# Moving gated products, centring, key folding and per-tile softmax between engines in the last two stages of a two-layer transformer kernel

## The chip, the cores and the metric

The kernel runs on the 8 cores of one Trainium2 chip, four cores to a die. Each core works on 4 of the 32 sequences (256 rows of x); there is no exchange between cores. The metric is the device time in microseconds of the slowest core. In what follows PE is TensorE, PEld its weight loads, DVE VectorE, ACT ScalarE, POOL GpSimd, SP SyncE.

## The reference

Two layers, each an attention and a feed-forward network (FFN), on x of 32 x 64 x 256:

```python
x = x + _L0_xattn_ref(_layernorm(x), ctx_2048, Wq, bq, Wkv, bkv, Wp, bp)   # fake-quantised, all 2048 keys
x = x + _L0_ffn_ref(_layernorm(x), w1, g1, w2, g2, w3, g3)                 # ternary weights, 8-bit activations
x = x + _L1_xattn_ref(_layernorm(x), ctx_2048, itok, W_kvc, W_dq, W_uq, W_qr, W_uk, W_kr, W_uv, W_o)
x = x + _L1_ffn_ref(_layernorm(x), w_gate_up, w_proj)                      # ternary by groups of 64

# in _L0_ffn_ref
swish = silu(_linear_bit(x, w1, g1)); x_v = _linear_bit(x, w2, g2)
return _linear_bit(swish * x_v, w3, g3)        # _linear_bit: rmsnorm times g, rounded to 8 bits by the row's largest value
# in _L1_xattn_ref, 16 heads
kv_c = kv @ W_kvc; q_c = q @ W_dq                                           # latents of 64 and 96
scores = (q_nope . k_nope + q_rope . k_rope) * scale                        # q_nope = q_c @ W_uq, k_nope = kv_c @ W_uk
attn = softmax(where(mask, scores, NEG)); out = (attn @ v) @ W_o            # v = kv_c @ W_uv
```

## The kernel before

All code is written engine by engine: in each stage every engine has its own function, and it carries out its instructions in the order in which they are written, waiting on semaphores. A stage ends when all engines have ended their functions.

There are four stages. Up to 163.98 us: keys, values and queries of the first attention (`l0_keys_values`), then that attention (`l0_attention`). The middle stage, `l0_project_ffn` (L1101), runs to 210.05 us: it divides the attention's output by its sums (L1237), transposes it and multiplies by Wp (L1348), adds it to x (L1246), and computes the first FFN in two tiles of 128 rows: row statistics, x times the gains g1 and g2 (L1254, tile `f_xg`), largest values, rounding by ACT (L1183), transposes, the products with w1 and w2 (L1373) in four halves, silu on ACT (L1193), the product of the two (L1281, tile `f_h`), times g3 (L1283, `f_hg`), largest value (L1285), the inverse scale (L1289), rounding, transposes, the product with w3 (L1402), the addition to x (L1304), and for the second attention statistics of x, centring (L1310, `f_xc`), transposes and the product with w_dq (L1417), whose rows are scaled by the root (L1314), transposed and copied as `qc` (L1317).

Beside that chain the middle stage does work for later: POOL makes the last FFN's weights ternary in six groups of 128 x 1024 (`round_groups` L669, `detour` L680; six instructions each, L674 to L685), for which DVE gives sums and scales (`group_sums` L652, `group_scales` L659); PE transposes the groups (`turn_groups`) and ACT moves them (`move_groups`). PE also folds W_uq with W_uk (`fold_queries`, tile `wqk`) and W_uv with W_o (`fold_values`, `wvo`). Products without use, `keep_warm` (L892), fill PE's gaps in four places (6, 6, 6 and 4).

The last stage, `l1_attention_ffn` (L1427), makes for each head the rotated queries (L1687, times a table on DVE, L1558) and the latent ones (L1691, moved by ACT), for all 256 rows at once and four heads to a round; then for each of four sequences `b` the scores, two products per head (L1703, L1704), the mask (L1564), the row's top (L1566), the subtraction of it (L1570 on DVE for the first and last sequence, L1668 on POOL for the two others), exp on ACT, sum and inverse (L1574, L1576), and the probabilities (L1675 on POOL for three sequences, L1581 on DVE for the last). After these come transposes, the products with v and the folded output (L1724), the addition (L1591), row statistics, and the last FFN: x cut into three bf16 parts (L1599 makes the last part), gate and up (L1743), silu, product, transposes, projection (L1761) and the last addition (L1639).

## Time and profile before

| | us |
|---|---|
| median of 3 runs | 274.76 |
| lowest and highest | 274.54, 276.6 |
| profiled execution, its own time | 275.73 |
| its span on core 0, the slowest | 274.0 |

The profile is of core 0 in one execution; its times count from the span's start. A row of a timeline gives start, duration, engine, line, operation, output <- inputs and shapes, and in brackets how long the engine was idle before it and who released it. Rows that group instructions give the busy time in all and the mean of one in ns.

### The profile page before, as it was taken

The page shows a single profiled execution, that of the slowest core. Times are in us where ns is not written, and L with a number is a line of the kernel's source. Part 1 is how long each engine was busy: PE and PEld are TensorE (multiplying, and loading weights), DVE is VectorE, ACT ScalarE, POOL GpSimd, SP SyncE. Part 2 cuts the span into 40 slices and gives each one's busy share as a digit, 9 for nine tenths or more (in the row PEclk, how much of TensorE's full clock was granted, in tenths as well). Part 3 has the DMA queues.
Part 4 walks back from the last instruction along what each step waited for, and adds up shares of the span by engine and source line. Part 5 has one row for each costly group of instructions (what it writes and reads, how often), then busy time and mean ns, then how long its engine had stood idle before and what let it go on. Part 6 is the DMA issues. An engine that isn't in the chain of part 4 may idle for free. (4 is left out here: it accounts for less than half of the span.)

```text
span 274.0 us, 5030 instructions; the slowest of 8 cores (269.6 to 274.0 us)
## 1 busy us (share of the span) xinstructions
PE 206.8 (76%) x1945; PEld 137.5 (50%) x1945; DVE 220.2 (80%) x445; ACT 173.3 (63%) x207; POOL 164.2 (60%) x115
## 2 busy tenths in 40 slices
PE   3589998846559766776676598765648999798795
PEld 3465685544225443343343475522426889464474
DVE  1668589795998999999999967959997449847685
ACT  3307859879698999999989952695511153444410
POOL 7006536601356887997996759587493995797000
PEclk9999999979997999999999977997995799999999
DMA  3999200000999950000000003000000000000001
GB/s 85 279 263 320 51 1 0 2 0 26 136 140 257 244 221 7 2 0 2 0 2 1 4 2 115 0 2 0 0 0 4 0 0 5 0 0 2 0 0 38
DMA packets 9908, 15.15 MB, mean 55 GB/s; under 512 B 1341, under 2 KB 7549, under 8 KB 9662
## 3 DMA queue, kind: packets, MB, share of 16 engines
q1 hardware_dynamic: 7550, 13.28, 17.0%
q0 software_dynamic: 2336, 1.57, 4.8%
q8 instruction: 15, 0.25, 0.4%
q14 instruction: 7, 0.06, 0.1%
HBM read 16.16 MB, written 0.26 MB: 60 GB/s over the span
## 5 line engine op out<-in xcount | busy, mean ns | idle before, releaser
L1020 DVE TENSOR_SCALAR_CACHE_REDUCE neg_scores<-ps_s,neg_q_step 128x1024 f32<-128x1024 f32 x64 | 80.2, 1280 | 2.7 <-PE ps_s L967 2.7
L1088 POOL TENSOR_SCALAR probsT<-words 128x2048 bf16<-128x2048 uint8 x31 | 58.5, 1897 | 21.1 <-ACT words L943 13.2
L1049 ACT ACTIVATE probs<-neg_scores,exp_bias 128x2048 uint8<-128x2048 f32 x32 | 63.8, 1996 | 2.5 <-DVE exp_bias L1025 2.5
L967 PE MATMUL ps_s<-kT,qT 128*128 128x512 bf16 x128 | 36.1, 387 | 7.1 <-DVE neg_scores L1020 5.2
L977 PE MATMUL ps_w<-ident,probs 128*128 128x128 bf16 x244 | 19.3, 223 | 17.2 <-DVE words L941 10.0
L977 PEld LDWEIGHTS ps_w<-ident,probs 128*128 128x128 bf16 x244 | 14.9, 99 | 30.1 <-issue 25.9
L527 POOL TENSOR_TENSOR rest<-kf,parts 128x1024 f32<-128x1024 f32 x4 | 8.5, 2128 | 23.7 <-ACT parts L442 23.7
L943 ACT ACTIVATE words<-ps_w 128x1024 uint16<-128x1024 uint16 x20 | 20.3, 1016 | 3.2 <-PE ps_w L977 3.2
L342 PE MATMUL ps_k<-w_qkv,condT 128*128 128x256 f32 x64 | 18.1, 417 | 4.8 <-DMA condT<-in_condT 4.6
L674 POOL TENSOR_TENSOR g_hat<-g_w,g_inv 128x1024 bf16<-128x1024 bf16 x6 | 11.4, 1901 | 16.6 <-issue 9.5
L991 PE MATMUL ps_o<-v_int,probsT 128*128 128x16 bf16 x512 | 17.7, 170 | 4.3 <-POOL probsT L1088 2.3
L967 PEld LDWEIGHTS ps_s<-kT,qT 128*128 128x128 bf16 x128 | 9.1, 97 | 20.5 <-DVE neg_scores L1020 15.4
L991 PEld LDWEIGHTS ps_o<-v_int,probsT 128*128 128x128 bf16 x512 | 16.2, 97 | 5.2 <-POOL probsT L1088 3.0
L342 PEld LDWEIGHTS ps_k<-w_qkv,condT 128*128 128x128 f32 x64 | 12.1, 210 | 9.1 <-DMA w_qkv<-in_W_k 4.8
L373 PE MATMUL ps_v<-condT,w_qkv 128*128 128x512 f32 x32 | 14.5, 595 | 0.0
L684 POOL TENSOR_TENSOR g_hat<-g_hat,g_w 128x1024 bf16<-128x1024 bf16 x6 | 13.6, 2266 | 0.4
L685 POOL TENSOR_TENSOR g_w<-g_w,g_hat 128x1024 bf16<-128x1024 bf16 x6 | 13.5, 2242 | 0.5
L394 PE MATMUL ps_t<-ident,parts 128*128 128x128 bf16 x128 | 9.4, 240 | 5.5 <-DVE kT L579 4.5
L394 PEld LDWEIGHTS ps_t<-ident,parts 128*128 128x128 bf16 x128 | 8.7, 109 | 6.8 <-DVE kT L579 4.9
L1491 ACT ACTIVATE a_qn<-ps_aq 128x512 f32<-128x512 f32 x4 | 2.4, 597 | 15.0 <-PE ps_aq L1691 15.0
L677 POOL TENSOR_TENSOR g_hat<-g_hat,g_scale 128x1024 bf16<-128x1024 bf16 x6 | 11.4, 1899 | 0.5
L529 POOL TENSOR_TENSOR parts<-rest,parts 128x1024 bf16<-128x1024 f32 x4 | 8.5, 2131 | 5.2 <-ACT parts L446 5.2
(296 smaller groups left out, 506.6 us busy)
## 6 DMA issues: line engine op xcount, KB each, us to landing
w_o<-in_W_oH SPq DMA_DIRECT2D x1, 2048.0 KB, 24.0
condT<-in_condT SPq DMA_DIRECT2D x3, 512.0 KB, 9.7
w<-in_L_ffn_w1T SPq DMA_DIRECT2D x1, 1024.0 KB, 13.4
w<-in_L_ffn_w2T SPq DMA_DIRECT2D x1, 1024.0 KB, 14.8
w<-in_L_ffn_w3T SPq DMA_DIRECT2D x1, 1024.0 KB, 18.1
g_w<-in_L_ffn_w_gate_up POOLq DMA_DIRECT2D x1, 1024.0 KB, 15.0
...
```

The costliest lines, as they stand in the source:

```text
L342: pe.matmul(ps_k[:, i, :], condT[:, b, tok], w[:, b, D:2 * D], start=(b == 0), stop=False)
L373: last = pe.matmul(ps_v[n % 2][:], w[:, b, 2 * D + c * P:2 * D + (c + 1) * P], condT[:, b, j * 512:(j + 1) * 512], start=(b == 0), stop=(b ...
L394: last = pe.transpose(ps_t[i % TURNED][:, a, :], rows[:, a, :], k.ident16[:])
L684: link(pool.tensor_tensor(hat, hat, w, ALU.subtract))
L685: pool.tensor_tensor(w, w, hat, ALU.add).then_inc(k.g_made, 1)
L943: eng.activation(to, source, ACT.Copy).then_inc(words_by_act, 1)
L967: last = pe.matmul(ps_s[m % SLOTS][:, j * 512:(j + 1) * 512], k.qT[:, t, h % 2, h // 2, :], k.kT[:, h // 2, cols], start=True, stop=True)
L977: last = pe.transpose(to, rows[:, b * P:(b + 1) * P], k.ident16[:])
L991: last = pe.matmul(k.ps_o[:, n * HD0:(n + 1) * HD0], probsT[:, n % BUFS, b, r, :], k.v_int[:, b, r, h * HD0:(h + 1) * HD0], start=(b + r = ...
L1020: vec.tensor_scalar(neg[:, n % NEGS, c * HALF:(c + 1) * HALF], ps_s[m % SLOTS][:], k.neg_q_step[:, t, h:h + 1], None, ALU.mult, ALU.min, a ...
L1049: act.activation(probs[:, n % BUFS, :], neg[:, n % NEGS, :], ACT.Exp, bias=bias[:, n % BUFS:n % BUFS + 1], scale=-1.0, accum_out=k.expsum[ ...
L1088: pool.tensor_scalar(probsT[:, n % BUFS], flat(words[:, n % WORD_BUFS]).bitcast(U8).rearrange("p (b n r) -> p b r n", r=2, n=P), 1.0, 0.0, ...
```

## The change

In the middle stage:

- DVE's sums and scales of weight groups 2 and 3 leave the front of the stage; group 2 is done between the second and the third `f_h`, groups 3 to 5 in the last stage. Sums go to PSUM.
- The gains g1 and g2 are loaded one stage earlier, and ACT copies them to PSUM (`ps_gains`), from where the product with x reads them.
- The product with g3 goes from DVE to POOL, in four halves; DVE takes four half maxima and joins them. POOL stops in the midst of groups 1 and 2 (`ternary_groups`, `scale_groups`, `detour` are called apart).
- The centring of x for the second attention goes from DVE to ACT; DVE goes on to the root directly.
- `wqk` is laid out for keys: each sequence's keys are folded with it (`fold_keys`, tile `kk`), in four parts over three pairs of PSUM banks; three parts are moved by ACT, one by DVE.
- One of four `fold_values` stays at the front, not three. `keep_warm` is called with 3 and 3 at the front and no more after.

In the last stage:

- Rotated queries are made for 128 rows and four heads at a time (`rotate`), the first tile's before the second's; the scores of the latent part are one product per half of the heads, with `kk` (`score_latent`). The latent queries and their moves are gone.
- DVE does all four subtractions, with tops in PSUM, and the probabilities of two sequences, with sums in PSUM; POOL does the probabilities of two.
- POOL's groups 3, 4 and 5 follow one another behind that; the transposes and moves of groups 3 to 5 stand later in PE's and ACT's order.

The lines that carry this (line numbers of the new file differ from the profile's):

```diff
-            group_sums(k, vec, 2, 4)
-            group_scales(k, vec, 2, 4)
...
                 link(vec.scalar_tensor_tensor(xg[:, t].rearrange("p j b n -> p j (b n)"), k.x[:, t, :].unsqueeze(1).to_broadcast(shape),
-                                              norm["mv"][:, t, 0:1], gains[:], ALU.subtract, ALU.mult))
+                                              norm["mv"][:, t, 0:1], ps_gains, ALU.subtract, ALU.mult))
...
-                vec.wait_ge(h_ready, 2 * t + 2)
-                vec.tensor_tensor(hg[:, t], flat(h[:, t]), gain3[:], ALU.mult).then_inc(hg_ready, 1)
-                vec.wait_ge(hg_ready, t + 1)
-                link(vec.tensor_reduce(hmax[:, t:t + 1], hg[:, t], AX.X, ALU.max, apply_absolute_value=True))
+                    if n == 1:
+                        group_sums(k, vec, 2, 3, to=ps_sums)
+                        group_scales(k, vec, 2, 3, sums=ps_sums)
+            for t in range(NT):
+                for j in range(2):
+                    vec.wait_ge(hg_ready, 2 * t + j + 1)
+                    link(vec.tensor_reduce(hmax2[:, t, j:j + 1], hg[:, t, j * N2:(j + 1) * N2], AX.X, ALU.max, apply_absolute_value=True))
+                link(vec.tensor_scalar(hmax[:, cols[t]], hmax2[:, t, 0:1], hmax2[:, t, 1:2], None, ALU.max))
...
+            move_keys_by_vec(k, vec, 1, ps_kk[KEYS_TO[1]])
...
-                vec.tensor_scalar(flat(xc[:, t]), k.x[:, t, :], k.norm2["mv"][:, t, 0:1], None, ALU.subtract).then_inc(centred, 1)
+                vec.tensor_scalar(minus_mean[:, cols[t]], k.norm2["mv"][:, t, 0:1], -1.0, None, ALU.mult).then_inc(mean_ready, 1)
...
+            def centre(t):
+                act.wait_ge(mean_ready, t + 1)
+                act.activation(flat(xc[:, t]), k.x[:, t, :], ACT.Identity, bias=minus_mean[:, t:t + 1]).then_inc(centred, 1)
...
+                pool.tensor_tensor(hg[:, t, j * N2:(j + 1) * N2], h[:, t, j], gain3[:, j * N2:(j + 1) * N2], ALU.mult).then_inc(hg_ready, 1)
...
+def fold_keys(k, pe, a, to):
+
+    for i in range(2):
+        for r in range(2):
+            half = slice(r * KVC, (r + 1) * KVC)
+            last = pe.matmul(to[r][0:QC, i, :], k.wqk[half, 2 * a + i, :], k.kvT[half, r, :], start=True, stop=True)
+    last.then_inc(k.kk_made, 1)
...
+            def score_latent(b):
+                keys = slice(b * S, (b + 1) * S)
+                for r in range(2):
+                    pe.matmul(ps_s[b][r * S:(r + 1) * S], k.qc[:, keys], k.kk[:, r, :, keys], start=True, stop=False)
```

The order of each engine's instructions shows three places. DVE in the middle stage, from the first `f_h` to the inverse scale; before:

```order
L1281 SCALAR_TENSOR_TENSOR f_h<-ps_fh,f_level,f_sil 128x512 x2
L1283 TENSOR_TENSOR f_hg<-f_h,gain 128x1024
L1285 TENSOR_REDUCE f_hmax<-f_hg 128x1
L1281 SCALAR_TENSOR_TENSOR f_h<-ps_fh,f_level,f_sil 128x512 x2
L1283 TENSOR_TENSOR f_hg<-f_h,gain 128x1024
L1285 TENSOR_REDUCE f_hmax<-f_hg 128x1
L1287 TENSOR_SCALAR f_hstep<-f_hmax,f_hfloor 128x1 x2
L1289 RECIPROCAL f_hinv<-f_hstep 128x1 x2
```

and now, from the second `f_h` on (`ps_ft` holds the group's sums):

```order
L668 TENSOR_REDUCE ps_ft<-g_w 128x16
L678 TENSOR_SCALAR ps_ft<-ps_ft 128x16
L679 TENSOR_SCALAR g_scale<-ps_ft 128x16
L680 RECIPROCAL g_inv<-g_scale 128x16
L1360 SCALAR_TENSOR_TENSOR f_h<-ps_fh,f_level,f_sil 128x512 x2
L1367 TENSOR_REDUCE f_hmax<-f_hg 128x1 x2
L1368 TENSOR_SCALAR f_hmax<-f_hmax 128x1
L1367 TENSOR_REDUCE f_hmax<-f_hg 128x1 x2
L1368 TENSOR_SCALAR f_hmax<-f_hmax 128x1
L1370 TENSOR_SCALAR f_hstep<-f_hmax,f_hfloor 128x1 x2
L1372 RECIPROCAL f_hinv<-f_hstep 128x1 x2
```

The products with g3 are gone from DVE, the sum of a group stands between the `f_h`, and the maxima come after the last `f_h`. ACT in the middle stage, from the copies of the attention's columns to the first silu; before (`wqk`, `wvo`: folded weights):

```order
L1172 ACTIVATE attn_cols<-ps_ft,v_step 128x2x128 x2
L861 ACTIVATE wqk<-ps_fh 96x512 x2
L1178 ACTIVATE f_floor<-var_ln 128x1
L877 ACTIVATE wvo<-ps_fh 128x512 x3
L1183 ACTIVATE f_rounded<-f_xg,consts,f_inv 128x256 x2
L1178 ACTIVATE f_floor<-var_ln 128x1
L1187 ACTIVATE f_qT<-ps_ft,consts 128x512
L1206 ACT_TABLE_LOAD
```

and now:

```order
L1238 ACTIVATE attn_cols<-ps_ft,v_step 128x2x128 x2
L1270 ACTIVATE ps_o<-gains 128x512
L1242 ACTIVATE f_floor<-var_ln 128x1
L893 ACTIVATE wqk<-ps_fh 128x384 x2
L1247 ACTIVATE f_rounded<-f_xg,consts,f_inv 128x256 x2
L934 ACTIVATE wvo<-ps_fh 128x512
L1251 ACTIVATE f_qT<-ps_ft,consts 128x512
L1242 ACTIVATE f_floor<-var_ln 128x1
L1279 ACT_TABLE_LOAD
```

Two moves of `wvo` went behind, one stands after the rounding, the first root stands ahead of the moves, and the gains' copy is new. PE in the last stage, from its start to the first transposes of probabilities, now:

```order
L1792 MATMUL ps_aq<-qc,wqr 128x128 x16
L1798 MATMUL ps_as<-kk,qc 64x512 x4
L1805 MATMUL ps_as<-kT,a_qr 64x64 x32
L1792 MATMUL ps_aq<-qc,wqr 128x128 x4
L1792 MATMUL ps_ax<-qc,wqr 128x128 x4
L1792 MATMUL ps_aq<-qc,wqr 128x128 x4
L1792 MATMUL ps_ax<-qc,wqr 128x128 x4
L1798 MATMUL ps_aq<-kk,qc 64x512 x4
L1805 MATMUL ps_aq<-kT,a_qr 64x64 x32
L1817 MATMUL ps_ap<-ident,a_probs 128x128 x4
```

Before, 16 products of 256 columns (L1687) and 8 more (L1691) stood ahead of the first score.

## Rows read from the trace of the kernel before

**Rows 1.** The page's first line.

```profile
span 274.0 us, 5030 instructions; the slowest of 8 cores (269.6 to 274.0 us)
```

**Rows 2.** DVE groups by form, 164 to 274: busy us, mean ns | idle before.

```profile
L1558 DVE TENSOR_TENSOR a_qr<-ps_aq,q_tab 128x512 f32<-128x512 f32 x8 | 5.5, 684 | 5.7 <-PE ps_aq L1687 5.7
L1283 DVE TENSOR_TENSOR f_hg<-f_h,gain 128x1024 f32<-128x1024 f32 x2 | 5.5, 2730 | 0.1
L1310 DVE TENSOR_SCALAR f_xc<-x,mv_ln 128x256 f32<-128x256 f32 x2 | 4.0, 2031 | 0.0
...
L1581 DVE TENSOR_TENSOR a_probs<-a_ex,a_total 128x512 f32<-128x512 f32 x1 | 2.4, 2442 | 0.0
L1285 DVE TENSOR_REDUCE f_hmax<-f_hg 128x1 f32<-128x1024 f32 x2 | 2.4, 1220 | 0.1
L656 DVE TENSOR_REDUCE g_inv<-g_w 128x16 f32<-128x1024 bf16 x2 | 2.4, 1214 | 0.3 <-PEq L1166 0.3
```

**Rows 3.** POOL groups by form, 164 to 274.

```profile
L1675 POOL TENSOR_TENSOR a_probs<-a_ex,a_total 128x512 f32<-128x512 f32 x3 | 3.1, 1043 | 1.6 <-DVE a_total L1576 1.6
```

**Rows 4.** Timeline, 164 to 181: start us, us, engine, line, what.

```profile
168.32 1.99 PE L1348 MATMUL ps_fh<-wp,attn_cols 128*128 128x256 f32 x8 [0.93 <-ACT attn_cols L1172]
...
170.16 0.42 DVE L1246 TENSOR_TENSOR x<-ps_fh,x 128x256 f32<-128x256 f32 x1 [1.32 <-DMA gain<-in_L_ffn_g]
...
171.62 1.27 DVE L1254 SCALAR_TENSOR_TENSOR f_xg<-x,mv_ln,gains 128x512 f32<-128x512 f32 x1
...
172.94 2.89 PE L871 MATMUL ps_fh<-w_o,uvT 128*64 128x256 f32 x24
...
176.34 0.74 DVE L1254 SCALAR_TENSOR_TENSOR f_xg<-x,mv_ln,gains 128x512 f32<-128x512 f32 x1
176.37 1.08 ACT L1183 ACTIVATE f_rounded<-f_xg,consts,f_inv 128x256 f32<-128x256 f32 x2
...
179.12 1.90 POOL L674 TENSOR_TENSOR g_hat<-g_w,g_inv 128x1024 bf16<-128x1024 bf16 x1 [4.25 <-issue]
...
180.37 0.67 ACT L1193 ACTIVATE f_sil<-ps_fh,f_level 128x512 f32<-128x512 f32 x1
```

**Rows 5.** Timeline, 187 to 194, DVE.

```profile
187.63 1.41 DVE L1281 SCALAR_TENSOR_TENSOR f_h<-ps_fh,f_level,f_sil 128x512 f32<-128x512 f32 x2
...
193.26 0.22 DVE L1289 RECIPROCAL f_hinv<-f_hstep 128x1 f32<-128x1 f32 x2
```

**Rows 6.** Timeline, 196 to 210, DVE and PE.

```profile
196.26 0.69 DVE L1299 COPY f_hT<-ps_fh 128x1024 bf16<-128x1024 bf16 x1
...
205.40 2.02 PE L1417 MATMUL ps_fh<-w_dq,f_xcT 128*128 128x96 f32 x8 [0.24 <-ACT f_xcT L1227]
...
207.21 1.91 PE L892 MATMUL ps_ft<-tern,ident 128*128 128x512 bf16 x4
...
209.59 0.42 DVE L1317 COPY qc<-ps_fh 96x256 f32<-96x256 f32 x1 [0.95 <-PE ps_fh L1422]
```

**Rows 7.** Windows: stretch, length, busy us (x) of PE, PEld, DVE, ACT, POOL, then PE's granted clock.

```profile
210.20:215.60 5.40, 5.29 (x14) 4.13 (x15) 3.54 (x6) 0.00 (x0) 5.05 (x4) 0.52 0.01 3
215.60:224.00 8.40, 8.40 (x49) 7.19 (x48) 4.15 (x6) 2.74 (x5) 8.02 (x5) 1.00 0.00 0
```

**Rows 8.** Timeline of the last stage.

```profile
210.31 3.75 PE L1687 MATMUL ps_aq<-qc,wqr 96*128 96x256 f32 x8 [0.76 <-PEq L1166]
...
226.03 0.69 DVE L1564 SCALAR_TENSOR_TENSOR a_sm<-ps_as,mask 128x512 f32<-128x512 f32 x1 [2.23 <-PE ps_as L1704]
...
236.90 2.44 DVE L1581 TENSOR_TENSOR a_probs<-a_ex,a_total 128x512 f32<-128x512 f32 x1
...
241.95 0.42 DVE L1591 TENSOR_TENSOR x<-ps_as,x 128x256 f32<-128x256 f32 x1 [2.61 <-PE ps_as L1724]
...
248.24 2.89 PE L1743 MATMUL ps_aq<-wguT,h_parts 128*128 128x512 bf16 x12
...
271.32 0.48 DVE L1639 SCALAR_TENSOR_TENSOR x<-ps_as,h_rms,x 128x256 f32<-128x256 f32 x1
```

More of the change, by code:

```diff
@@ L105, in vec_chain, with pool_chain, link @@
     return link
+def pool_chain(k, pool):
+    def link(*several):
+        for ins in several:
+            k.pool_count += 1
+            ins.then_inc(k.pool_steps, 1)
+        pool.wait_ge(k.pool_steps, k.pool_count)
+    return link
 def rsqrt(vec, link, y, v, tmp):
@@ L790, in load @@
             sp.dma_start(dst[:], k.ins[name]).then_inc(k.vo_loaded, DMA)
+        for dst, name in ((k.gains[:, 0, :], "L0_ffn_g1"), (k.gains[:, 1, :], "L0_ffn_g2")):
+            sp.dma_start(dst, k.ins[name].partition_broadcast(P)).then_inc(k.gains_loaded, DMA)
     def clear(self, pool):
@@ L853, in fold_queries @@
     pe.wait_ge(k.qk_loaded, 3 * DMA)
-    for h in range(H1 // 2):
-        last = pe.matmul(to[:, h, :], k.uqT[:, j * (H1 // 2) + h, :], k.ukT[:, j * (H1 // 2) + h, :], start=True, stop=True)
+    for n in range(H1 // 2):
+        p, r = divmod(n, 2)
+        h = j * (H1 // 2) + n
+        last = pe.matmul(to[r * KVC:(r + 1) * KVC, p, :], k.ukT[:, h, :], k.uqT[:, h, :], start=True, stop=True)
     last.then_inc(k.qk_made, 1)
@@ L1172, in _ @@
                 act.activation(cols[:, :, b, :], ps_cols[:, :, b, :], ACT.Copy, scale=k.v_step[:, b:b + 1]).then_inc(cols_ready, 1)
-            for j in range(2):
-                move_queries(k, act, j, ps_qk[j])
             def root(t):
@@ L1213, in _ @@
             silu(3)
+            act.activation(k.unused[:], k.ones[:, 0:1], ACT.Sqrt)
             square(1)
@@ L1351, in _ @@
                 fold_queries(k, pe, j, ps_qk[j])
-            for a in range(EARLY_FOLDS):
-                fold_values(k, pe, a, ps_vo[a % 2])
             pe.wait_ge(k.tern_ready, NW)
@@ L1488, in _ @@
         def _(act):
-            for g in range(G):
-                act.wait_ge(q_made, 3 * g + 3)
-                act.activation(qn[:, 2 * g:2 * (g + 1), :], ps_q[2][:], ACT.Copy).then_inc(nope_ready, 1)
-                if g == 1:
-                    move_groups(k, act, 2, ps_g4[0])
+            act.activation(k.unused[:], k.ones[:, 0:1], ACT.Exp)
             def exp(b):
@@ L1583, in _ @@
-            shift(0)
-            for b in range(BO):
-                if b + 1 < BO:
-                    shift(b + 1)
-                divide(b)
+                link(vec.tensor_reduce(totals[b], ex[:, b], AX.X, ALU.add))
+                inverse = vec.reciprocal(totals[b], totals[b])
+                if b < 2:
+                    inverse.then_inc(inverse_ready, 1)
+                else:
+                    link(inverse)
+                    vec.tensor_tensor(probs[:, b], ex[:, b], totals[b].unsqueeze(2).to_broadcast([P, HP, S]), ALU.mult).then_inc(probs_by_vec, 1)
@@ new lines, in _ @@
+            group_sums(k, vec, 3, 4, to=ps_sums[0])
+            rope(0)
+            rope(1)
+            group_scales(k, vec, 3, 4, sums=ps_sums[0])
+            rope(2)
+            rope(3)
+            group_sums(k, vec, 4, 5, to=ps_sums[1])
+            group_scales(k, vec, 4, 5, sums=ps_sums[1])
+            shift(0)
+            rope(4)
+            shift(1)
+            rope(5)
+            divide(0)
+            rope(6)
+            rope(7)
+            divide(1)
+            shift(2)
@@ L1589, in add @@
+            shift(3)
+            divide(2)
+            divide(3)
+            vec.wait_ge(probs_by_vec, 1)
+            group_sums(k, vec, 5, NR, to=ps_last_sums)
+            group_scales(k, vec, 5, NR, sums=ps_last_sums)
             def add(t):
@@ L1762, in project_h @@
                 last.then_inc(h_projected, 1)
-            for b in range(BO):
-                score(b)
-                if b == 1:
-                    turn_groups(k, pe, 3, ps_g4[1])
+            for n in range(G):
+                rotate(n)
+            score_latent(0)
+            score_latent(1)
+            score(0)
+            score(1)
+            for n in range(G, 2 * G):
+                rotate(n)
+            score_latent(2)
+            score_latent(3)
+            score(2)
+            score(3)
             turn_probs(0)
@@ L1788, in _ @@
             turn_h(0)
-            for n in range(2, 2 * NT):
-                gate_up(n)
-                turn_h(n - 1)
+            gate_up(2)
+            turn_groups(k, pe, 4, ps_g4[1])
+            turn_h(1)
+            gate_up(3)
+            pe.wait_ge(hT_ready, 2)
+            turn_groups(k, pe, 5, ps_g4[1])
+            turn_h(2)
+            pe.wait_ge(k.g_moved, NR)
             project_h(0)
```

295 lines of the change are left out of this document (166 added, 129 removed).

## The prediction

> **What bounds the kernel now.** I read the page's head first: the profiled execution's span is 274.0 us on core 0, and the other cores end up to 4.4 us earlier [rows 1]. Its own time is 275.73 us, 0.97 above the median of the three runs, so the sum below is made against 275.73 and 0.97 is taken off at the end. In the first two stages (up to 163.98 us) the diff adds only two loads of gains, at the end of SP's queue, where nothing waits for them, so I split the rest by its stages: middle 163.98 to 210.05, last 210.31 to the end.
>
> Then the groups of VectorE (DVE) instructions, to see which cost more than their size. The rotation L1558 reads one operand from PSUM and one from SBUF and takes 684 ns each of eight times, with GpSimd (POOL) busy 8.02 of 8.40 us in that stretch [rows 7]. L1283 has twice the elements, both operands in SBUF, and takes 2730 where 1.37 would do; L1310 should take a fraction of its 2031; L1581, of L1558's size, takes 2442 [rows 2]. The timeline shows the same line both ways: L1254 takes 1.27 us while POOL works and 0.74 in the 4.25 us in which it sits idle [rows 4]. So: a DVE instruction that reads or writes SBUF alone in these forms waits for POOL's current one, and one with an operand in PSUM doesn't. The reader should see that each such wait lies on the chain of the middle stage, where nearly every step is DVE, then ScalarE (ACT), then TensorE (PE).
>
> The third view is the granted clock: in 210.2 to 215.6 PE ran at 0.52, that is nearly all at 1.2 GHz, after a stretch with few matmuls; from 215.6 at 1.00, 2.4 GHz [rows 7].
>
> **The change, middle stage.** Times are on the clock of the trace; I walk the new order with durations of the old rows.
>
> A1, start to the first gated half (silu(0), L1193). Before, DVE sums and scales two weight groups, and its residual addition L1246 starts at 170.16, where it waited 1.32 for a DMA of gains, although the projection L1348 had its first half ready near 169.3 [rows 4]. The group work goes, the gains are loaded a stage earlier, and three of six warming matmuls go ahead of the transposes (1.91 for four at 1.2 GHz [rows 6]; three come back behind them, beside ACT's copies): L1348 starts near 167.4, the addition near 168.5, 1.7 earlier. L1254 reads its gains from PSUM: 0.5 less. ACT starts rounding at 176.37 before, behind three moves of folded values; now two query moves stand there and the rounding starts near 172.7. From there the order of ACT (one move, rows, root, table load) leads to silu(0) near 176.95 instead of 180.37: **-3.4**. The new copy of the gains to PSUM stands on ACT in front of the first root; it ends near 167.9, ahead of the variance at 170.0, so it costs nothing, and would cost its 0.6 if L1348 came earlier than that.
>
> A2, to the last h (L1281). Between the second and third h, DVE does L1283 and the maximum L1285: 2.73 + 1.22. In their place stand one group's sum and its three small steps: 1.21 + 0.7 [rows 2]. **-2.0**: the last h ends near 183.6 instead of 189.04 [rows 5].
>
> A3, to the inverse scale (L1289, 193.26). The product with g3 moves to POOL in four halves of 1.04 each, the price of L1675 [rows 3], behind POOL's rounding of group 1, which ends near 178.7, just when h(0) is ready. DVE keeps four half-sized maxima in a row, 4 x 0.69, and two small joins. 187.5 less 183.6 is 3.9 against 4.2: **-0.4**. ACT's table load for the root now lies beside these maxima. POOL costs 1.04 where an unhindered DVE would take 0.69; the Trainium skill (GPSIMD Engine Reference, section 4.1) says that a two-input elementwise operation is about twice as slow on GpSimd as on VectorE. By that rule a half would be 1.37, the last product 0.3 later, and the time 263.3 instead of 263.0; I keep the row.
>
> A4, to the statistics of x: the same chain, but two copies of keys (0.69 each) stand on DVE between L1299 and the addition, beside a projection of 1.1. **+0.3.**
>
> A5, to the product with w_dq (L1417, 205.40). L1310 takes 4.06 for two instructions on DVE [rows 2], and the root's chain stands behind it. Now ACT centres (two, some 0.55 each, after two one-column steps) and DVE goes straight to the root. Centring, transposes, one move of 0.6 and L1417's 2.02 give 4.6 from the statistics to the scaling against 7.3: **-2.7**. The keys' folding on PE (two of four) must fit in front of the transposes: as 64-row products they should run in pairs, since L871 ran 24 in 2.89, 0.12 each, where L1348 needs 0.25 [rows 4]. In a row they cost about 1.0 more here.
>
> A6: four warming matmuls took 1.91 at 1.2 GHz in front of the last transposes [rows 6]; they go: **-0.9**, so qc is copied near 200.4 instead of 209.59.
>
> Middle stage: -3.4 - 2.0 - 0.4 + 0.3 - 2.7 - 0.9 = **-9.1**.
>
> **Last stage**, in time from its first instruction (210.31 before [rows 8]).
>
> B1, first softmax step. Before 226.03, so 15.7 in: all query products of both tiles, and the latent ones that now no longer exist, stand ahead of it, the first of them at the lower clock. Now PE needs four rotations, two latent products and a score; DVE needs two group sums, their small steps and four rotations: 2 x 1.21 + 2 x 1.0 + 4 x 0.68 = 7.1, and is the later one. PE's price for a 128-column pass isn't in the trace. L1687's eight 256-column passes took 3.75 at 1.2 GHz [rows 8], 0.23 each at 2.4; half the columns is 0.12 below, 0.23 above if loading a new weight each time is what counts. I take 0.12, as weights load beside matmuls in all those rows: 32 passes are 3.8. At 0.23 the first softmax step would come 3.7 later.
>
> B2, to the last probability: before 236.90 + 2.44, so 29.0. DVE now does all four shifts (three of 0.69 and gaps, 2.1) with tops in PSUM, four rotations (0.7), two short divisions (0.95) and two long (1.65): 8.4 + 2.8 + 1.9 + 3.3 = 16.4, with 0.6 of waits 24.2. POOL's two shifts and one of its three probability products move to DVE, but free of waits: the 2.44 becomes 0.69.
>
> B3, to the addition L1591: the last group's sum and scales (2.1) stand ahead on DVE, 26.3; PE's projection ends near 25.1. Before 31.6: **-5.4**.
>
> B4, addition to gate_up (L1743): 6.3 before, 6.3 after; the second half of a projection ends near 32.5.
>
> B5, to the last addition (271.32, 61.0 in). Before 23.1. POOL is released later but its group 5 is needed much later, since its transposes move behind the gating; two moves of 1.0 by ACT now stand between PE's products: 23.8. **+0.7.**
>
> Last stage -4.7. Sum: 275.73 - 9.1 - 4.7 = 261.9. Two allowances: the start of the last stage at 1.2 GHz again on the slowest core (2.6 us, at even odds 1.3), and a second wait of L1599's kind, which keeps two SBUF operands while POOL is now busy to the 42nd microsecond (0.8). 264.0 in the profile's own time; less 0.97, **263.0**.
>
> **Rivals.**
> The last stage keeps its length. PE pays 0.23 for a rotation's pass and the latent products don't pair: 64 passes at 0.11 more are 7, some 4.7 of it on the way, and B is zero: 267.7. For it: each rotation has new weights for half the columns. Against: the PE rows at 2.4 GHz show weights hidden.
>
> The operand in PSUM doesn't help: shifts and long divisions still wait for POOL, up to 1.75 each as in L1581. Six of them at half of that are 5.3, the two L1254 0.5: 268.8. Against it stands L1558, eight times at 684 beside a busy POOL.
>
> The slower one: of 22 warming matmuls 6 are left. If PE stays at 1.2 GHz from the transposes of h to the second softmax step, its path there, 6.9 in the middle (transposes 1.6, the FFN's last product 1.9, keys 0.9, L1417 2.0, small ones 0.5) and 7.6 in the last stage, doubles: 263.0 + 14.5 = 277.5. It is slower than before once more than 11.8 of that is at 1.2 GHz. For it: the stretch at 0.52 in rows 7 followed a thin one. Against: keys, folded values and transposes now fill the place of the warming matmuls. The Trainium skill (TensorE: Matmul & The Clock Gate, Part 1) says that the throttled clock is the default and that only activity releases it; by that rule this rival hangs on the filling work alone.
>
> **How the numbers follow.** My forecast 0.67; length kept 0.2; PSUM no help 0.07; clock 0.04; some mishap that leaves the time within 1% 0.02. One per cent (2.7 us) is about what a measurement of this kernel tells from no change. Faster by more: 0.67 + 0.2 + nearly all of 0.07 = 0.93; the same 0.03; slower 0.04. The range: 263.0 less both allowances and 1.9 for pairs that save more than I took gives 259; upwards it takes in the first two rivals and reaches 270.
>
> **What would show it.** Right: no DVE instruction but L1599's successor above its size; centring on ACT; the last stage starting near 201; first softmax step 7 to 9 in; last probability near 24; PE at 1.00 through most of 190 to 201. Wrong: rotations at 0.2 a pass; POOL's products with g3 late against h; ACT's moves holding the centring; a clock near 0.5 in both stages.

## The result, and the profile after

The changed kernel takes 266.81 us (median of 4 runs, 265.95 to 267.46), beside 275.68 for the kernel before in the same session: a ratio of 0.967, with a 95% interval of 0.963 to 0.972, that is 8.9 us less. The prediction said 263.0, ratio 0.957: the direction and the range held, and the gain was 2.9 us smaller than forecast. In some executions, whatever the kernel, the cores of a die run at a lower clock and the time is some per cent longer; the ratios leave such executions out, while the medians given for experiments 6 and 7 contain some.

The profiled execution took 267.15 us in its own time; its slowest core is now core 7, not core 0. First the page's first line, which answers to [rows 1]:

```profile
span 265.1 us, 4884 instructions; the slowest of 8 cores (261.3 to 265.1 us)
```

and, of the view by cores, the spans and mean granted clocks of cores 0 and 7:

```profile
core 0: 261.3 us, clock 0.948
...
core 7: 265.1 us, clock 0.942
```

The forms that answer to [rows 2, 3], 166 to the end (busy us, mean ns | idle before):

```profile
L1367 DVE TENSOR_REDUCE f_hmax<-f_hg 128x1 f32<-128x512 f32 x4 | 2.7, 684 | 0.1
L1711 DVE TENSOR_TENSOR h_parts<-h_rest,h_parts 128x256 bf16<-128x256 f32 x2 | 2.1, 1032 | 1.0 <-ACT h_parts L1625 1.0
L1333 DVE SCALAR_TENSOR_TENSOR f_xg<-x,mv_ln,ps_o 128x512 f32<-128x512 f32 x2 | 1.5, 739 | 0.0
L1665 DVE TENSOR_TENSOR a_sm<-a_sm,ps_as 128x512 f32<-128x512 f32 x2 | 1.4, 687 | 0.1
...
L1675 DVE TENSOR_TENSOR a_probs<-a_ex,ps_aq 128x512 f32<-128x512 f32 x2 | 1.4, 686 | 0.1
...
L1410 POOL TENSOR_TENSOR f_hg<-f_h,gain 128x512 f32<-128x512 f32 x4 | 5.0, 1270 | 0.6 <-DVE f_h L1360 0.4
```

Everything that the change gave an operand in PSUM runs at its size: 0.69 for subtraction (L1665) and long division (L1675), where L1581 took 2442 ns; 0.74 for both products with x (L1333). Of the forms that waited, only L1711, the old L1599, still has two operands in SBUF and a mean of more than twice its size (1032 ns, for 425 without the wait in experiment 9), as the prediction's second allowance had it.

The middle stage, timeline (answers to [rows 4 to 6]; the stage starts at 166.0 on this core, 163.98 on core 0 before):

```profile
177.39 0.67 ACT L1257 ACTIVATE f_sil<-ps_fh,f_level 128x512 f32<-128x512 f32 x1
...
184.27 0.75 DVE L1360 SCALAR_TENSOR_TENSOR f_h<-ps_fh,f_level,f_sil 128x512 f32<-128x512 f32 x1 [0.95 <-ACT f_sil L1257]
...
188.68 0.22 DVE L1372 RECIPROCAL f_hinv<-f_hstep 128x1 f32<-128x1 f32 x2
...
199.67 0.54 DVE L1397 TENSOR_SCALAR f_qc_rows<-ps_fh,rstd 128x96 f32<-128x96 f32 x2 [0.53 <-PE ps_fh L1513]
```

And the last stage, whose first instruction is at 202.16 (answers to [rows 8]):

```profile
202.16 6.86 PE L1792 MATMUL ps_aq<-qc,wqr 96*128 96x128 f32 x32 [1.59 <-PEq L1232]
...
211.87 0.69 DVE L1662 SCALAR_TENSOR_TENSOR a_sm<-ps_as,mask 128x512 f32<-128x512 f32 x1 [0.27 <-PE ps_as L1805]
...
217.32 1.16 PE L1792 MATMUL ps_ax<-qc,wqr 96*128 96x128 f32 x8 [1.49 <-DVE a_qr L1656]
218.41 3.33 PE L1798 MATMUL ps_aq<-kk,qc 96*64 96x512 f32 x8
...
222.99 0.69 DVE L1662 SCALAR_TENSOR_TENSOR a_sm<-ps_aq,mask 128x512 f32<-128x512 f32 x1 [2.92 <-PE ps_aq L1805]
...
232.10 0.36 DVE L1703 TENSOR_TENSOR x<-ps_as,x 128x256 f32<-128x256 f32 x1
...
239.18 2.97 PE L1847 MATMUL ps_aq<-wguT,h_parts 128*128 128x512 bf16 x13
...
262.51 0.48 DVE L1751 SCALAR_TENSOR_TENSOR x<-ps_as,h_rms,x 128x256 f32<-128x256 f32 x1
```

The reader should see two things here that the forecast did not have. The 32 passes of rotations take 6.86, 0.21 each, while eight passes of the same form at 217.32 take 1.16. And PE stands idle for 1.49 in front of the fourth rotation of the second tile, after which its eight latent passes take 3.33; DVE then waits 2.92 for the scores. The windows (same columns as [rows 7]) give the granted clock:

```profile
200.00:202.00 2.00, 0.54 (x2) 0.25 (x2) 0.63 (x2) 0.85 (x1) 1.55 (x2) 0.93 0.02 4
202.00:204.00 2.00, 1.84 (x9) 1.87 (x9) 1.23 (x1) 1.49 (x2) 1.85 (x1) 0.50 0.04 8
...
210.00:212.00 2.00, 2.00 (x51) 1.43 (x47) 1.62 (x5) 0.00 (x0) 1.83 (x3) 1.00 0.00 0
...
216.00:218.00 2.00, 0.68 (x6) 0.69 (x7) 1.97 (x4) 0.63 (x1) 0.00 (x0) 1.00 0.00 0
...
220.00:222.00 2.00, 2.00 (x16) 0.78 (x14) 0.08 (x1) 0.00 (x0) 1.84 (x2) 0.50 0.00 0
```

Twice PE goes thin (0.54 busy of 2.00, then 0.68) and falls to 1.2 GHz just behind. Before, only core 0 had started its last stage so [rows 7]; core 1 of the kernel before did the same L1687 as in [rows 8] at 2.4 GHz, behind its warming products:

```profile
208.43 1.72 PE L892 MATMUL ps_ft<-tern,ident 128*128 128x512 bf16 x4
...
211.13 1.97 PE L1687 MATMUL ps_aq<-qc,wqr 96*128 96x256 f32 x8 [0.76 <-PEq L1166]
```

Here are the same places in the timelines of all eight cores. The middle stage counts from its first DVE instruction, the last from its first rotation:

| | before, core 0 | before, other cores | predicted | after |
|---|---|---|---|---|
| first silu | 16.4 | 14.9 to 17.3 | 13.0 | 11.4 to 12.6 |
| inverse scale | 29.3 | 25.4 to 29.3 | 23.5 | 22.6 to 23.0 |
| copy of qc | 45.6 | 43.0 to 45.7 | 36.5 | 34.5 to 35.8 |
| start of the last stage | 46.3 | 43.7 to 46.4 | 37.2 | 36.0 to 36.5 |
| first softmax step, in the last stage | 15.7 | 13.2 | 7.1 | 8.3 (four cores), 9.7 to 9.8 (three), 6.8 (one) |
| third one | 20.2 | 17.7 | | 19.4 to 20.9 |
| first addition (L1591, L1703) | 31.6 | 29.1 | 26.3 | 28.5 to 28.6 (five), 30.0 (three) |
| last addition | 61.0 | 58.5 | 56.4 | 58.9 to 59.1 (five), 60.3 to 60.5 (three) |

The gain lies in the middle stage (9.9 us on core 0, 7.3 to 10.4 on the others). The last stage, where 4.7 were promised, is not shorter than it was on seven of eight cores (58.9 to 60.5 to its last addition, for 58.5); only beside core 0's 61.0 it gained. The four cores at 8.3 are those with their first silu at 12.6, the others have it at 11.4, so what a core does in the last stage was set before it.

### The profile page after: what moved, and what is told of

Its sections match the earlier page's. It is cut to its first block and busy times, and to the rows that moved or that the text cites. A ratio compares the mean times of both kernels' runs of the same rounds, so it can differ in the third digit from the quotient of the medians.

```text
span 265.1 us, 4884 instructions; the slowest of 8 cores (261.3 to 265.1 us)
## 1 busy us (share of the span) xinstructions
PE 204.8 (77%) x1865; PEld 134.3 (51%) x1865; DVE 211.6 (80%) x456; ACT 175.7 (66%) x214; POOL 164.6 (62%) x116
## 3 DMA queue, kind: packets, MB, share of 16 engines
q0 software_dynamic: 2336, 1.57, 4.7%
## 5 line engine op out<-in xcount | busy, mean ns | idle before, releaser
L1145 POOL TENSOR_SCALAR probsT<-words 128x2048 bf16<-128x2048 uint8 x31 | 58.5, 1897 | 22.0 <-ACT words L1000 13.2
L1024 PE MATMUL ps_s<-kT,qT 128*128 128x512 bf16 x128 | 38.9, 412 | 6.7 <-DVE neg_scores L1077 4.9
L1034 PEld LDWEIGHTS ps_w<-ident,probs 128*128 128x128 bf16 x244 | 15.2, 101 | 29.3 <-issue 26.1
L354 PE MATMUL ps_k<-w_qkv,condT 128*128 128x256 f32 x64 | 17.5, 407 | 6.0 <-DMA condT<-in_condT 5.8
L354 PEld LDWEIGHTS ps_k<-w_qkv,condT 128*128 128x128 f32 x64 | 11.8, 205 | 10.2 <-issue 7.7
L697 POOL TENSOR_TENSOR g_hat<-g_hat,g_scale 128x1024 bf16<-128x1024 bf16 x6 | 11.4, 1896 | 5.6 <-DVE f_h L1378 4.7
L385 PE MATMUL ps_v<-condT,w_qkv 128*128 128x512 f32 x32 | 14.5, 595 | 0.0
L406 PE MATMUL ps_t<-ident,parts 128*128 128x128 bf16 x128 | 10.1, 249 | 5.5 <-DVE kT L591 4.5
L688 POOL TENSOR_TENSOR g_hat<-g_w,g_inv 128x1024 bf16<-128x1024 bf16 x6 | 11.4, 1900 | 2.6 <-POOLq L1015 2.2
L711 POOL TENSOR_TENSOR g_w<-g_w,g_hat 128x1024 bf16<-128x1024 bf16 x6 | 12.7, 2120 | 0.5
L710 POOL TENSOR_TENSOR g_hat<-g_hat,g_w 128x1024 bf16<-128x1024 bf16 x6 | 12.7, 2122 | 0.4
L406 PEld LDWEIGHTS ps_t<-ident,parts 128*128 128x128 bf16 x128 | 9.3, 114 | 6.8 <-DVE kT L591 4.9
L574 DVE TENSOR_REDUCE ps_small<-ps_k 128x64 f32<-128x1024 f32 x4 | 4.9, 1230 | 9.0 <-PE ps_k L341 9.0
## 6 DMA issues: line engine op xcount, KB each, us to landing
uqT<-in_W_uqT SPq DMA_DIRECT2D x1, 768.0 KB, 10.7
```

Source lines behind the costliest of these rows:

```text
L354: pe.matmul(ps_k[:, i, :], condT[:, b, tok], w[:, b, D:2 * D], start=(b == 0), stop=False)
L385: last = pe.matmul(ps_v[n % 2][:], w[:, b, 2 * D + c * P:2 * D + (c + 1) * P], condT[:, b, j * 512:(j + 1) * 512], start=(b == 0), stop=(b ...
L406: last = pe.transpose(ps_t[i % TURNED][:, a, :], rows[:, a, :], k.ident16[:])
L710: link(pool.tensor_tensor(hat, hat, w, ALU.subtract))
L711: pool.tensor_tensor(w, w, hat, ALU.add).then_inc(k.g_made, 1)
L1024: last = pe.matmul(ps_s[m % SLOTS][:, j * 512:(j + 1) * 512], k.qT[:, t, h % 2, h // 2, :], k.kT[:, h // 2, cols], start=True, stop=True)
```

## The experiments

Theory P: the last stage's gain is there, but PE gives it back, once at the stage's start and once at the fourth rotation, by waiting and then running at 1.2 GHz. Theory D: DVE is the later engine there, and PE's waits are its shadow. For the middle stage the steps A2 to A5 were each undone alone. As a control the changed kernel ran once more.

> The changed kernel itself, as a control beside the edits of the same call: 266.8, ratio 0.967 to the kernel before; all theories agree.

It took 266.17 us, ratio 0.966 (0.964 to 0.969), and its eight cores show the same patterns: first softmax step at 6.8, 8.3 or 9.7 to 9.8.

### Experiment 1: the second tile's latent scores ahead of its fourth rotation

```diff
-            for n in range(G, 2 * G):
+            for n in range(G, 2 * G - 1):
                 rotate(n)
             score_latent(2)
             score_latent(3)
+            rotate(2 * G - 1)
```

> The second tile's latent scores are issued ahead of its fourth rotation instead of behind it. Theory P (the last stage lost its gain on PE: PE idles 1.49 in front of the fourth rotation, waiting for DVE, and then runs the latent scores at 1.2 GHz): the idle time goes, the second tile's latent scores take 1.94 instead of 3.33, the third subtraction (DVE, sequence 2) starts 2.2 to 2.9 earlier counted from the stage's start, and the time is 264.2 (263.5 to 265.0). Theory D (DVE is the later of the two here and PE's wait is only its shadow): the third subtraction moves by less than 0.5 and the time is 266.8 within 0.8.

Measured: 265.86 us, ratio 0.965 (0.962 to 0.968). The timeline of its core 0, whose last stage starts at 199.79:

```profile
211.97 1.94 PE L1798 MATMUL ps_aq<-kk,qc 96*64 96x512 f32 x8
213.84 1.16 PE L1792 MATMUL ps_ax<-qc,wqr 96*128 96x128 f32 x8
215.78 2.08 PE L1805 MATMUL ps_aq<-kT,a_qr 128*64 128x64 f32 x64 [0.78 <-DVE a_qr L1656]
...
232.96 1.90 DVE L1711 TENSOR_TENSOR h_parts<-h_rest,h_parts 128x256 bf16<-128x256 f32 x1 [0.48 <-ACT h_parts L1625]
```

The mechanism is that of theory P: latent scores 1.94, third softmax step 2.2 earlier on the cores with the same start (19.4 becomes 17.2), first addition at 26.3. The time is not: it gained some tenths, inside the uncertainty, where 2.6 was expected. The last row says where it went. Everything comes 2.2 earlier, and L1711 now meets a POOL instruction and takes 1.90 where the changed kernel's first one took 0.49: the second tile's addition behind it lies 8.7 after the first one instead of 7.3. The end moves by 1.0 only.

### Experiment 2: products without use in the gap

```diff
-            for n in range(G, 2 * G):
+            for n in range(G, 2 * G - 1):
                 rotate(n)
+            keep_warm(pe, ps_o0[:], k.ident16[:], flat(k.g_w[:, 0])[:, 0:512], 7)
+            rotate(2 * G - 1)
             score_latent(2)
```

> Seven products without use (512 columns, 1.5 us at 2.4 GHz) stand in PE's idle place ahead of the fourth rotation of the second tile; the order is otherwise that of the changed kernel. If the low clock there follows PE's idle time: granted clock 1.00 through the second tile's latent scores, which take 1.94 instead of 3.33, third subtraction 1.4 to 1.7 earlier, time 265.2. If those eight products are dear for another reason (their bank, their weights): 3.3 at a clock of 1.00, and 266.8 or up to 0.5 more.

Measured: 264.43 us, ratio 0.961 (0.958 to 0.963). Core 0:

```profile
214.07 1.68 PE L949 MATMUL ps_ao<-g_w,ident 128*128 128x512 bf16 x7
215.72 1.16 PE L1792 MATMUL ps_ax<-qc,wqr 96*128 96x128 f32 x8
216.81 1.94 PE L1798 MATMUL ps_aq<-kk,qc 96*64 96x512 f32 x8
```

With that idle time filled and PE's order otherwise the same, eight passes take 1.94, and on all eight cores the third softmax step follows the second after 6.8, where it took 8.5 (10.0 on one core) without them. It is the clock, not the bank or the weights; the wait of 1.49 itself is DVE's, since the rotation starts no earlier (15.2 in, as on core 7 of the changed kernel).

### Experiment 3: products without use at the end of the middle stage

```diff
             last.then_inc(qc_made, 1)
+            pe.wait_ge(k.g_moved, 1)
+            warm(3)
...
             last.then_inc(qc_turned, 1)
+            warm(4)
```

> Three products without use stand ahead of the last two transposes of the middle stage and four behind them. If the last stage starts at 1.2 GHz because PE stands nearly idle for the 4 us before: the 32 passes of rotations take 4.2 on all cores instead of 5.4 to 6.9, the first softmax step comes 7.0 to 7.3 in (8.3 to 9.7 before the edit), and the time is 264.6 (264.0 to 265.8). If the low clock comes from elsewhere: the rotations stay at 5.4 to 6.9 and the time is 266.8 to 267.3.

Measured: 266.02 us, ratio 0.965 (0.961 to 0.969). Core 0:

```profile
199.04 0.81 PE L949 MATMUL ps_ft<-tern,ident 128*128 128x512 bf16 x3
...
202.20 3.99 PE L1795 MATMUL ps_aq<-qc,wqr 96*128 96x128 f32 x32 [0.75 <-PEq L1232]
```

The rotations take 3.99 (0.125 a pass, the 0.12 of B1) and the first softmax step is 6.8 in on all eight cores. On six of them the gap at the fourth rotation then passes at 2.4 GHz too, and the last addition is 56.2 in; on the other two the clock falls there (3.68), and the last additions are 58.9 and 60.4 in; on the core with 60.4 the first L1714, the changed kernel's L1711, also takes 2.08. The slowest core sets the time, so the median hardly moves: six of eight cores say what the edit is worth, the time does not.

### Experiment 4: operands back to SBUF

```diff
-                                              norm["mv"][:, t, 0:1], ps_gains, ALU.subtract, ALU.mult))
+                                              norm["mv"][:, t, 0:1], k.gains[:], ALU.subtract, ALU.mult))
...
-    tops = [bank[:, 0:HP] for bank in flat_s]
...
+    top = k.sb("a_top", [P, BO, HP])
...
+    tops = [top[:, b] for b in range(BO)]
```

The sums of the last two sequences go back likewise.

> The tops and sums of the softmax and the gains of the product with x lie in SBUF again; all else is the changed kernel. Theory S (a DVE instruction with SBUF operands alone waits for POOL's current one, and an operand in PSUM spares the wait): the first product with x takes 1.3 instead of 0.74; of the four maxima (0.69), four subtractions (0.69) and two long divisions (0.69) several take 1.2 to 2.4; from the first softmax step to the first addition of the last stage 2 to 5 longer; time 269 to 272. Theory N (where the operand lies does nothing): each keeps its 0.69 to 0.75, and the time is 266.5 within 0.8.

Measured: 269.11 us, ratio 0.974 (0.967 to 0.982). Two stretches of its slowest core, 5; the last row is POOL's:

```profile
170.19 1.42 DVE L1333 SCALAR_TENSOR_TENSOR f_xg<-x,mv_ln,gains 128x512 f32<-128x512 f32 x1
...
212.24 1.31 DVE L1667 TENSOR_TENSOR a_sm<-a_sm,a_top 128x512 f32<-128x512 f32 x1
...
215.51 0.69 DVE L1667 TENSOR_TENSOR a_sm<-a_sm,a_top 128x512 f32<-128x512 f32 x1
...
227.01 0.95 DVE L1667 TENSOR_TENSOR a_sm<-a_sm,a_top 128x512 f32<-128x512 f32 x1
...
228.83 0.69 DVE L1677 TENSOR_TENSOR a_probs<-a_ex,a_total 128x512 f32<-128x512 f32 x1
...
228.95 1.48 POOL L690 TENSOR_SCALAR g_hat<-g_q 128x1024 bf16<-128x1024 int8 x1
```

Theory S holds, at the low end: both products with x wait (1.42 and 1.46 for 0.74), two of four subtractions do (1.31 and 0.95), none of the maxima and neither long division. The long divisions were not spared: each began 0.12 before POOL's next instruction, which then took 1.48 instead of 1.04 and 2.33 instead of 1.90, so here it is POOL that waited. The subtraction at 215.51 found POOL idle. From first softmax step to first addition it is 1.9 longer on cores that start at 8.3 (some 0.9 of it a longer wait of DVE for PE) and 0.5 on those that start at 6.8. The start of the last stage comes 1.1 later (median of the cores). The interval of the time overlaps the control's, so the waits are shown by the rows more than by the time. The price of 5.3 that the second rival put on six waits was too high.

### Experiment 5: the product with g3 back on DVE

```diff
+                vec.tensor_tensor(hg[:, t], flat(h[:, t]), gain3[:], ALU.mult).then_inc(hg_ready, 2)
...
-            for n in range(2 * NT):
-                gain(n)
-            pool.wait_ge(h16_ready, NT)
```

With it one maximum per tile, and POOL's group 1 in one piece.

> The product with g3 goes back to DVE (two of 128x1024 with SBUF operands), with one maximum each, and POOL no longer stops between its groups. Theory M (terms A2 and A3: DVE's own product beside a busy POOL is what was late): each product takes 2.0 to 2.8, the inverse scale comes 2.0 to 3.2 later in the middle stage (23.0 becomes 25 to 26.2), the start of the last stage 1.2 to 3.2 later (POOL no longer ends late there), time 268 to 269.5. Theory Z (DVE was waiting for ACT and PE between the halves anyway): the inverse scale moves by less than 0.7, time within 0.8 of 266.5.

Measured: 269.74 us, ratio 0.977 (0.970 to 0.983). Its slowest core, DVE and then POOL:

```profile
180.91 1.32 DVE L1364 TENSOR_TENSOR f_hg<-f_h,gain 128x1024 f32<-128x1024 f32 x1
...
186.80 2.66 DVE L1364 TENSOR_TENSOR f_hg<-f_h,gain 128x1024 f32<-128x1024 f32 x1
...
181.24 2.74 POOL L697 TENSOR_TENSOR g_hat<-g_hat,g_scale 128x1024 bf16<-128x1024 bf16 x1
```

On seven cores the inverse scale comes at 26.8 instead of 23.0: 3.8, more than the 2.0 to 3.2 of theory M; on the slowest, core 5, whose rows these are, it comes at 24.8, some 2 later than on the cores with the same first silu (11.4). Theory Z falls. The third row shows that the waiting goes both ways: beside the first product it is POOL that takes 2.74 where its instruction needs 1.90. The last stage starts 3.1 later on the seven (39.5 after the middle one, for 36.4). On five of eight cores it then starts at 2.4 GHz and is 2.7 shorter, but not on the slowest one.

### Experiment 6: the centring back on DVE

```diff
-            for t in range(NT):
-                centre(t)
...
-                vec.tensor_scalar(minus_mean[:, cols[t]], k.norm2["mv"][:, t, 0:1], -1.0, None, ALU.mult).then_inc(mean_ready, 1)
+                vec.tensor_scalar(flat(xc[:, t]), k.x[:, t, :], k.norm2["mv"][:, t, 0:1], None, ALU.subtract).then_inc(centred, 1)
```

> The centring of x goes back from ACT to DVE, ahead of the root. Theory M (term A5): the two instructions take 1.5 to 2.1 each beside a busy POOL, the scaling of the rows comes 2.2 to 3.7 later in the middle stage (33.9 becomes 36.1 to 37.6), time 268.7 to 270. Theory Q (PE's folding of keys sets the place of the transposes, so it is no matter who centres): the scaling moves by less than 1, time within 1.0 of 266.5.

Measured: 273.28 us, ratio 0.985 (0.974 to 0.995).

```profile
195.46 3.80 DVE L1391 TENSOR_SCALAR f_xc<-x,mv_ln 128x256 f32<-128x256 f32 x2
...
242.65 2.08 DVE L1709 TENSOR_TENSOR h_parts<-h_rest,h_parts 128x256 bf16<-128x256 f32 x1 [0.48 <-ACT h_parts L1623]
```

The two take 3.80, and the rows are scaled 3.5 later (33.9 becomes 37.4): theory M in its place and size. The last stage starts 2.8 later (median), and by the ratios the edit costs some 5 us, more than the 2.2 to 3.5 of theory M. The rest lies in the last stage, in the clock and in a wait for POOL: on the slowest core, 7, the windows give 0.50 for 200 to 204 and 0.56 for 220 to 224, and on five cores the last stage is 63.4 long to the end of its last addition, where the changed kernel has 59.4 to 61.0. On the same five cores the first L1709 (L1711 in the changed kernel) takes 2.08 to 2.15, where the changed kernel's takes 0.48 to 0.68, and the second addition lies 9.2 to 9.3 behind the first instead of 7.3 to 7.5.

### Experiment 7: POOL's last three instructions moved out of the middle stage

```diff
             detour(k, pool, 1)
-            ternary_groups(k, pool, 2)
...
-            scale_groups(k, pool, 2)
-            detour(k, pool, 2)
+            make_groups(k, pool, 2)
```

> POOL's first three instructions on weight group 2 go from the end of the middle stage to the front of the last one. If POOL's last instruction there holds the stage's end: the last stage starts 0.7 to 0.9 earlier after the copy of qc (1.5 becomes 0.7), and the time is 265.7; group 2 is ready 4 later, which PE's order leaves room for. If ACT's last move of a group holds it: 1.5 becomes 1.2 to 1.4, and the time is 266.3 within 0.6. If POOL's probabilities become late: the first addition of the last stage comes later than 28.6 and the time is 267 or more.

Measured: 267.18 us, ratio 0.965 (0.954 to 0.976); the interval is too wide to tell a time from the control's. First POOL's last instruction in the middle stage of the changed kernel, on core 7, where the last stage starts at 202.16:

```profile
200.59 1.04 POOL L690 TENSOR_SCALAR g_hat<-g_q 128x1024 bf16<-128x1024 int8 x1
```

Then core 0 of this run:

```profile
200.74 3.99 PE L1790 MATMUL ps_aq<-qc,wqr 96*128 96x128 f32 x32 [0.77 <-PEq L1232]
...
214.93 3.68 PE L1796 MATMUL ps_aq<-kk,qc 96*64 96x512 f32 x8
```

POOL did hold the stage's end: the idle time in front of the rotations is 0.77 instead of 1.59, and the stage starts 0.7 to 0.8 after the copy of qc on all eight cores, where the changed kernel has 1.55 on seven. Six of the cores also start at 2.4 GHz, and then lose it at the fourth rotation: 3.68 there, and the first addition is at 28.6 or 28.7, as before.

### Experiment 8: experiments 1 and 3 together

> The useless products at the end of the middle stage and the earlier latent scores of the second tile together; nothing else. Theory C (both halves of the last stage's lost gain are PE at 1.2 GHz, once after the stage's start and once after the wait at the fourth rotation): no core falls to 1.2 GHz in the first 20 us of the last stage; first softmax step 6.8 in and third subtraction 15.7 in on all eight cores, first addition 24.8, last addition's end 56.7 to 57.2; time 262.5 to 263.5. Theory K (the clock falls anyway, only elsewhere): some cores still show a first addition at 26 to 28 and the time is 265 to 266.5.

Measured: 263.50 us, ratio 0.953 (0.947 to 0.958). All eight cores now show the same last stage: first softmax step 6.8, third 15.7, first addition 24.8, last addition 56.5 in. Theory C holds, and theory K falls.

### Experiment 9: the remainder in PSUM

```diff
-                act.activation(parts[:, 1, t], rest[:, t], ACT.Copy).then_inc(mid_ready, 1)
+                act.activation(parts[:, 1, t], ps_hx[:, t], ACT.Copy).then_inc(mid_ready, 1)
...
-                vec.tensor_tensor(rest[:, t], ps_hx[:, t], parts[:, 0, t], ALU.subtract).then_inc(rest_ready, 1)
+                vec.tensor_tensor(ps_hx[:, t], ps_hx[:, t], parts[:, 0, t], ALU.subtract).then_inc(rest_ready, 1)
...
-                vec.tensor_tensor(parts[:, 2, t], rest[:, t], parts[:, 1, t], ALU.subtract).then_inc(parts_ready, 1)
+                vec.tensor_tensor(parts[:, 2, t], ps_hx[:, t], parts[:, 1, t], ALU.subtract).then_inc(parts_ready, 1)
```

> The remainder from which the last FFN cuts its third bf16 part stays in PSUM (written in place) instead of SBUF; all else is the changed kernel. Theory S (an operand in PSUM spares the wait for POOL): both instructions that make the third part take 0.42 to 0.5, where one of the two took 1.57 to 1.58; first gate and up to its end 13.6 becomes 12.6 to 13.6; time 266.0 (265.5 to 266.8). Theory N: one of them keeps 1.5, time 266.5 within 0.6.

Measured: 266.52 us, ratio 0.965 (0.959 to 0.971): no change that can be told.

```profile
L1711 DVE TENSOR_TENSOR h_parts<-ps_ax,h_parts 128x256 bf16<-128x256 f32 x2 | 0.8, 425 | 0.9 <-ACT h_parts L1625 0.9
```

The instruction loses its wait (a mean of 425 ns for 1032). In this order only the second tile's waits, which PE does not need so soon: of 1.1 us, 0.1 to 0.2 reach the end.

### Experiment 10: four edits together

Experiments 1, 3 and 9, and 7 with the rest of group 3 behind the probabilities:

```diff
-            round_groups(k, pool, 3)
+            ternary_groups(k, pool, 3)
             for b in range(2):
...
+            scale_groups(k, pool, 3)
             detour(k, pool, 3)
```

> Four edits together: useless products at the end of the middle stage, second tile's latent scores ahead of its fourth rotation, POOL's start on group 2 moved to the last stage (and the rest of group 3 behind the probabilities), the remainder in PSUM. Theory C with S and POOL as the one that held the stage's end: last stage starts 35.6 after the middle one instead of 36.4, first addition 24.8 in, both third parts at 0.5, last addition's end 55.2 to 56.0; time 260.2 to 261.8. If the clock falls anyway on some core: 263.5 to 265.5.

Measured: 261.66 us (median of 6), ratio 0.947 (0.943 to 0.951): faster than both kernels, by some 5 us than the changed one. Core 0, whose last stage starts at 201.14; one row is POOL's:

```profile
201.14 3.99 PE L1794 MATMUL ps_aq<-qc,wqr 96*128 96x128 f32 x32 [0.30 <-PEq L1232]
...
211.86 1.94 PE L1800 MATMUL ps_aq<-kk,qc 96*64 96x512 f32 x8
...
225.98 0.36 DVE L1705 TENSOR_TENSOR x<-ps_as,x 128x256 f32<-128x256 f32 x1
...
232.78 2.12 POOL L711 TENSOR_TENSOR g_w<-g_w,g_hat 128x1024 bf16<-128x1024 bf16 x1
232.83 0.42 DVE L1713 TENSOR_TENSOR h_parts<-ps_ax,h_parts 128x256 bf16<-128x256 f32 x1 [0.45 <-ACT h_parts L1627]
...
256.24 0.48 DVE L1753 SCALAR_TENSOR_TENSOR x<-ps_as,h_rms,x 128x256 f32<-128x256 f32 x1
```

Beside experiment 8, where the instruction that makes the third part took 1.89, the last addition comes 55.1 in instead of 56.5. This 1.4 is put down to the remainder in PSUM; POOL's order differs between the two as well, but POOL's L711 covers all of DVE's 0.42 at 232.83, so the place that cost a wait before is there and costs none. The last stage starts 36.0 after the middle one, not the 35.6 expected, as the four products without use now end last there.

## Why the prediction was right, and where it was not

**The middle stage: right, a little undersized.** On core 0 in both profiles A1 is -3.8 (forecast -3.4), A2 -1.9 (-2.0), A3 -0.6 (-0.4), A4 and A5 together -3.3 (-2.4), A6 -1.1 (-0.9): 10.7 to the copy of qc against 9.1. The reasons stood up to undoing: A2 with A3 cost 3.8 undone on seven cores, and A5 3.5, above its 2.7. The 3.8 is to be held against 4.3 and not against 2.4, as the group's sum of 1.9 stayed between the halves in experiment 5. What was not in the sum is the stage's end: POOL finishes its rounding of group 2 behind all others and holds the last stage's start by 0.8 (experiment 7).

**One price in A3 went to the other side.** I kept 1.04 for POOL's half product by L1675's row; it took 1.27. The Trainium skill (GPSIMD Engine Reference, section 4.1) puts a two-input elementwise operation on GpSimd at about twice VectorE's time; the trace agrees, with 1.27 to DVE's 0.69. It changed nothing here, since the last product had room behind DVE's maxima.

**The step that failed: A6 with the first allowance, and with them B1 to B3.** A6 booked the removal of four warming products as 0.9 gained, and the low clock at the stage's start as a risk of the slowest core alone, 2.6 at even odds. Before, seven of eight cores began the last stage at 2.4 GHz behind those products. Now seven of eight fall to 1.2 GHz and are 1.5 or 3.0 late at the first softmax step (8.3 and 9.8 for 6.8). Two edits bring the clock back: with seven products at the end of the middle stage all eight cores start at 2.4 GHz (experiment 3), and without any product, but with POOL's hold of 0.8 gone, six do (experiment 7). So the cause is shown to be PE's thin stretch in front of the last stage; how much of it the four products had and how much POOL's late end, which A6 did not have either, is not separated. The rival that named this mechanism put it at 14.5 and gave it 0.04. Of its two places only the last stage came: in the middle stage core 7 ran at 1.00 from 190 to 200. Both falls together make the last stage 2.7 to 4.3 longer (58.9 to 60.5 for 56.2 on six cores of experiment 3). With only the gap at the fourth rotation filled (experiment 2) seven cores are at 57.7 or at 58.9 to 59.2, so the start has 1.5 or 2.7 to 3.0 of it and the gap some 1.3; on the core that starts at 2.4 GHz the gap alone costs 2.9 (59.1 for 56.2).

**B2 had a second, unforeseen fall.** The sum gave 0.6 of waits up to the last probability. In fact PE waits 1.49 for a rotation bank, because DVE's product with the table stands behind the second subtraction, falls to 1.2 GHz, and DVE then waits 2.92 for the third sequence's scores. Experiments 1 and 2 show both halves: filling the gap by useful or useless products brings the third step 2.2 or 1.7 earlier.

**The terms themselves were good at 2.4 GHz.** On the six cores of experiment 3 where the clock holds, the first softmax step is 6.8 in (forecast 7.1), the first addition 25.4 (26.3), the last one 56.2 (56.4), where the 0.9 less up to the first addition and the 0.8 more in B4 cancel; a pass of rotation costs 0.125 (0.12). B4 was 7.1 to 7.3, not 6.3, as PE's first half of the second projection, which stands in front of the transposes of x, starts 3.3 after the addition on core 0, where it started 2.4 after it before; B5 was 23.1 on core 0, as before, and 23.8 on the six cores, as forecast. The first rival, that the last stage keeps its length, came nearer in time (267.7, 0.9 off, where the forecast is 3.8 off), but its reason fell: at 2.4 GHz a pass is 0.125 and not 0.23. The prediction's own sign of being wrong, rotations at 0.2 a pass, did show, with 0.17 on four cores and 0.21 on three, but by the clock and not by the weights.

**What the reference hid.** I measured the last stage against core 0, the slowest, which alone had lost 2.5 to the low clock. Against the other seven the forecast was a gain of 2.1, not 4.7. The sum also took the start of the middle stage for fixed at 163.98. It lies between 163.3 and 166.0 on the cores of the changed kernel (164.0 to 166.7 before), and the slowest core is now the one that starts last. From core 0 before to core 7 after, the 8.9 of the spans are 2.0 more in front of the middle stage, 10.2 less in it and 0.7 less behind it. So the number stayed in its range partly by luck: the middle stage gave more than its terms and the two allowances took up 2.1, while 4.0 of the last stage's 4.7 were missing and the 2.0 stood in no term.

**Rival on PSUM operands.** Rightly a small chance: undone, the ratio is 0.974 against 0.966, some 2 us with intervals that overlap, by real waits (experiment 4), though in two of the six instructions of the softmax only. The allowance of 0.8 for L1711 named the right instruction, whose second took 1.57, but in this order it costs 0.1 to 0.2 (experiment 9); its first took 1.90 once the stage's timing shifted.

Still open: which cores fall at the fourth rotation. In experiment 3 six of eight cores, whose last stages are alike up to that point, do not, two do; these two had their first silu at 11.4, the six at 12.6. But in experiment 7 all six that started at 2.4 GHz do, five of them with 12.6.
